# A transformer block on eight cores: a reordered opening, the small parameters loaded through ScalarE's queue, and late attention scores written through five PSUM banks in turn

## The edit

- The loads of `tok` and `params` are issued by ScalarE's queue instead of being the first two issues of SyncE's queue.
- TensorE's opening has a new order: the second pair of transposes (`turn_own(2)`) stands before `ada_product(1)`, filler transposes (`keep_warm`, now 5 each time) stand in four places instead of one (6), and three of the first projection pieces stand before later steps of the `W_ada` product.
- VectorE makes the small bias vectors earlier, `parts_own(0)` before `modulation(1)`, the low part of the first Wk (before on GpSimd) and all four low parts of Wv (before, two on GpSimd). The statistics and normalisation of the other half of x are interleaved with the low parts of q and k in a new order, and ScalarE follows it.
- Half steps 24 to 29 take their score tiles in turn from five banks, `ps_x` and the four `ps_s`, and start when three of the four reads of the step before are done.
- From half step 28 on, ScalarE copies the turned reciprocals (`rb_out`) ahead of the exponential and no longer behind it.

```diff
--- before.py
+++ after.py
...
 ADA_W = DH
-WARM_X, WARM_ADA = 58, 6
+WARM_X, WARM_ADA = 58, 5
 KB = 1024
...
     xT_ready, xfull_done, x_hi, x_lo = (sem(n) for n in ("xT_ready", "xfull_done", "x_hi", "x_lo"))
-    wv_hi, wv_lo, wv_late_lo, v_mm, v_done = (sem(n) for n in ("wv_hi", "wv_lo", "wv_late_lo", "v_mm", "v_done"))
+    wv_hi, wv_lo, v_mm, v_done = (sem(n) for n in ("wv_hi", "wv_lo", "v_mm", "v_done"))
     wq_scaled, wq_hi, wk_hi, wq_lo, wk_lo = (sem(n) for n in ("wq_scaled", "wq_hi", "wk_hi", "wq_lo", "wk_lo"))
...
     FIRST_O = UNITS - NT
-    OUTPUT_AT = {2 * FIRST_O + 6: 0, 2 * FIRST_O + 8: 1}
+    OUTPUT_FIRST = 2 * FIRST_O + 6
+    OUTPUT_AT = {OUTPUT_FIRST: 0, OUTPUT_FIRST + 2: 1}
+    ROTATED = range(2 * FIRST_O, OUTPUT_FIRST)
+    def score_bank(g, j):
+        if g not in ROTATED:
+            return ps_s[j]
+        return (ps_x, *ps_s)[(GH * (g - ROTATED.start) + j) % (GH + 1)]
...
-            sp.dma_start(tok_i[:], io["tok"]).then_inc(cond_loaded, 16)
-            sp.dma_start(small["params"][:], io["params"]).then_inc(cond_loaded, 16)
             load_x(0)
...
-            low_wk(0)
-            for kt in range(KT // 2, KT):
-                pool.wait_ge(wv_hi, kt + 1)
-                pool.tensor_tensor(wv[1][:, kt], wv_raw[:, kt], wv[0][:, kt].bitcast(F32), ALU.subtract).then_inc(wv_late_lo, 1)
             for s in range(STEPS):
...
                 for kt in range(KT):
-                    if i == 0 and kt < KT // 2:
+                    if i == 0:
                         pe.wait_ge(wv_lo, kt + 1)
-                    elif i == 0:
-                        pe.wait_ge(wv_late_lo, kt + 1 - KT // 2)
                     for x, y in SPLIT:
...
                     pe.wait_ge(x_lo, 2 * KT)
+                elif g in ROTATED:
+                    if g == ROTATED.start:
+                        pe.wait_ge(proj_lo, NG * PROJ)
+                    pe.wait_ge(max_done if half == 0 else half_done, GH * (un if half == 0 else un + 1) - 1)
                 else:
...
                         rows = slice(j * DH, (j + 1) * DH)
-                        mm = pe.matmul(ps_s[j][:], qp[a % 2][x][rows, qcols], kp[a % 2][y][rows, kcols], start=(n == 0), stop=(n == TERMS - 1))
+                        mm = pe.matmul(score_bank(g, j)[:], qp[a % 2][x][rows, qcols], kp[a % 2][y][rows, kcols], start=(n == 0), stop=(n == TERMS - 1))
                 mm.then_inc(qk_done, 1)
...
             keep_warm(WARM_ADA)
+            turn_own(2)
             ada_product(1)
-            turn_own(2)
+            keep_warm(WARM_ADA)
             ada_turn(1)
+            keep_warm(WARM_ADA)
             ada_product(2)
+            keep_warm(WARM_ADA)
+            project_first(1, 0)
+            project_first(0, 0)
             ada_turn(2)
-            project_first(1, 0)
             ada_product(3)
-            project_first(0, 0)
+            project_first(1, 1)
+            project_first(0, 1)
             ada_turn(3)
-            for kt in range(1, KT):
+            for kt in range(2, KT):
                 project_first(0, kt)
...
+            def low_first_wk():
+                dve.wait_ge(wk_hi, 1)
+                dve.tensor_tensor(wqk[1][:, 1], wqk_raw[:, 1], wqk[0][:, 1].bitcast(F32), ALU.subtract).then_inc(wk_lo, 1)
             def low_first_wq():
...
             stats_x(0)
+            dve.tensor_scalar(bqs[:], bq, SC, None, ALU.mult).then_inc(bqs_done, 1)
+            dve.tensor_scalar(bada1[:, :, 0], bada[:, 0:KT], 1.0, None, ALU.add)
+            dve.tensor_copy(bada1[:, :, 1], bada[:, KT:2 * KT]).then_inc(bada_done, 1)
+            dve.wait_ge(bada_done, 1)
             dve.wait_ge(cexp_done, 1)
...
             normalise_x(1)
-            dve.tensor_scalar(bqs[:], bq, SC, None, ALU.mult).then_inc(bqs_done, 1)
-            dve.tensor_scalar(bada1[:, :, 0], bada[:, 0:KT], 1.0, None, ALU.add)
-            dve.tensor_copy(bada1[:, :, 1], bada[:, KT:2 * KT]).then_inc(bada_done, 1)
-            dve.wait_ge(bada_done, 1)
...
             modulation(0)
+            parts_own(0)
             modulation(1)
-            parts_own(0)
+            low_first_wk()
             low_first_wq()
+            parts_own(1)
             modulation(2)
-            parts_own(1)
             parts_own(2)
...
             parts_own(3)
-            for kt in range(KT // 2):
+            for kt in range(KT):
                 low_wv(kt)
+            stats_x(2)
             low_proj(0)
-            stats_x(2)
+            normalise_x(2)
             stats_x(3)
-            normalise_x(2)
+            low_proj(1)
             normalise_x(3)
-            low_proj(1)
             add_bv(0)
...
                     dve.wait_ge(mask_added, s + 1)
-                    dve.tensor_tensor_reduce(row[s % RING][:, keys], ps_s[j][:], row[s % RING][:, keys], -1.0, 3.0e38, ALU.add,
+                    dve.tensor_tensor_reduce(row[s % RING][:, keys], score_bank(g, j)[:], row[s % RING][:, keys], -1.0, 3.0e38, ALU.add,
                                              ALU.min, half_max[:, j:j + 1]).then_inc(half_done, 1)
...
                     dve.wait_ge(half_done, s + 1)
-                    dve.tensor_tensor_reduce(row[s % RING][:, keys], ps_s[j][:], row[s % RING][:, keys], -1.0, half_max[:, j:j + 1], ALU.add,
+                    dve.tensor_tensor_reduce(row[s % RING][:, keys], score_bank(g, j)[:], row[s % RING][:, keys], -1.0, half_max[:, j:j + 1], ALU.add,
                                              ALU.min, negmax[:, s:s + 1]).then_inc(max_done, 1)
...
                 if n == PROJ + 1:
-                    act.wait_ge(wv_lo, KT // 2)
-                    act.wait_ge(wv_late_lo, KT // 2)
+                    act.wait_ge(wv_lo, KT)
                 act.activation(part_of(n, 0), proj_bank(n), ACT.Identity, bias=bias_of(n)).then_inc(proj_hi, 1)
...
+            act.dma_start(tok_i[:], io["tok"]).then_inc(cond_loaded, 16)
+            act.dma_start(small["params"][:], io["params"]).then_inc(cond_loaded, 16)
             act.wait_ge(ang_ready, 1)
...
             ada_out(0)
+            full_own(0)
             ada_out(1)
             high_wk(0)
-            full_own(0)
             high_wq(0)
+            full_own(1)
             ada_out(2)
-            full_own(1)
             full_own(2)
...
             high_proj(1)
-            root_x(2)
-            root_x(3)
-            for m in range(NK // 2, NK):
-                normal_x(m)
+            for i in range(2, 4):
+                root_x(i)
+                normal_x(2 * i)
+                normal_x(2 * i + 1)
             turn_mask(0)
...
                 if half == 0 and w1 is not None:
+                    if g > WO_AT:
+                        rb_out(weighted_unit(g))
                     exponential(GH * w1 + 2)
-                    if weighted_unit(g) is not None:
+                    if weighted_unit(g) is not None and g <= WO_AT:
                         rb_out(weighted_unit(g))
...
+            rb_out(UNITS - 2)
             exponential(STEPS - 2)
-            rb_out(UNITS - 2)
             high_context(UNITS - 3)
```

## What the kernel has to compute

```python
emb = silu(sin_emb(timestep)) @ W_ada + b_ada
scale, shift = split(emb[:, None, :], 2, axis=-1)
x = ln(src) * (1.0 + scale) + shift
q, k, v = heads(x @ Wq + bq), heads(x @ Wk + bk), heads(x @ Wv + bv)
scores = einsum('bhqd,bhkd->bhqk', q / sqrt(32), k) + attention_bias
probs = softmax(where(src_mask, -inf, scores))
x = x + merge(einsum('bhqk,bhkd->bhqd', probs, v)) @ Wo + bo
h = ln(x) * g2 + beta2
y = x + gelu2(h @ W1 + b1) @ W2 + b2          # gelu2(x) = x * sigmoid(1.702 x)
# then each group of four channels (y0, y1, y2, y3) is rotated:
#  y0*ct + y1*st, -y0*st + y1*ct, y2*cp + y3*sp, -y2*sp + y3*cp
```

## The kernel as it stood

| what | us |
|---|---|
| median of 3 runs | 331.14 (330.57 to 331.26) |
| the profiled execution's own time | 333.92 |
| span of its slowest core (core 4) | 332.1 |
| spans of the other cores | 327.1 to 331.3 |
| TensorE busy | 312.4 (94%) |
| VectorE busy | 222.1 (67%) |
| ScalarE busy | 217.3 (65%) |
| GpSimd busy | 170.6 (51%) |
| mean granted TensorE clock, core 4 | 0.986 |
| mean granted TensorE clock, other cores | 0.982 to 0.997 |

### Profiler output for the unedited kernel

One profiled execution on the slowest core, in us unless ns is written; L12 is line 12 of the kernel. 1 busy time (PEld: TensorE's weight loads), 2 busy tenths in 40 slices (PEclk: granted clock), 3 DMA queues, 4 the chain that ended last, 5 costly groups with the idle time before them and its releaser, 6 DMA issues.

```text
span 332.1 us, 7453 instructions; the slowest of 8 cores (327.1 to 332.1 us)
## 1 busy us (share of the span) xinstructions
PE 312.4 (94%) x2848; PEld 247.1 (74%) x2848; DVE 222.1 (67%) x546; ACT 217.3 (65%) x400; POOL 170.6 (51%) x110
## 2 busy tenths in 40 slices
PE   7789999899999999999989897889999999999993
PEld 7558877677777777777767676678998888888872
DVE  3679467668777787777888873735744647655567
ACT  1475965689777998777988996587445364534420
POOL 1013799989889899879997595006001110100000
PEclk9999999999999999999999997979999999999998
DMA  6999990596767978678788994503002323210003
GB/s 126 280 339 276 314 324 23 175 234 194 194 199 186 288 203 230 191 196 203 215 228 199 359 128 136 194 3 128 0 2 63 100 92 109 80 65 0 1 2 126
DMA packets 15444, 53.20 MB, mean 160 GB/s; under 512 B 1968, under 2 KB 1968, under 8 KB 15280
## 3 DMA queue, kind: packets, MB, share of 16 engines
q1 hardware_dynamic: 15408, 52.72, 55.6%
HBM read 51.67 MB, written 1.05 MB: 159 GB/s over the span
## 4 chain that ended last, share of the span: by engine, by line
PE 75%; DVE 6%; ACT 6%; issue 6%; DMA 4%; SPq 1%; DVEq 0%; ACTq 0%
PE ps_pT L476 14%; PE ps_s L651 11%; PE ps_ctx L503 8%; PE ps_s L464 7%; PE ps_x L418 7%; PE ps_pT L642 6%; DMA ada<-in_W_ada 4%; PE ps_x L642 3%; ACT row L1104 3%; PE ps_ctx L642 3%; PE ps_x L527 3%; PE ps_x L430 3%; PE ps_pT L430 2%; PE ps_ctx L430 2%; DVE out_sb L963 1%
## 5 line engine op out<-in xcount | busy, mean ns | idle before, releaser
L378 POOL TENSOR_TENSOR row<-row,maskneg 128x1024 f32<-128x1024 f32 x64 | 136.3, 2153 | 22.1 <-DMA row<-in_bias 15.4
L1104 ACT ACTIVATE row<-row,negmax 128x1024 f32<-128x1024 f32 x64 | 73.8, 1153 | 3.4 <-DVE negmax L852 2.7
L476 PE MATMUL ps_pT<-ident,row 128*128 128x128 f32 x512 | 72.4, 283 | 1.5 <-ACT probT L687 0.9
L476 PEld LDWEIGHTS ps_pT<-ident,row 128*128 128x128 f32 x512 | 56.8, 144 | 16.2 <-issue 13.3
L687 ACT COPY probT<-ps_pT 128x512 f32<-128x512 f32 x80 | 45.3, 585 | 25.5 <-PE ps_pT L476 24.5
L852 DVE CUSTOM_DVE_ANT_0 row<-ps_s,row,half_max 128x512 f32<-128x512 f32 x64 | 45.0, 742 | 11.9 <-PE ps_s L464 11.9
L848 DVE CUSTOM_DVE_ANT_0 row<-ps_s,row 128x512 f32<-128x512 f32 x64 | 41.5, 687 | 8.1 <-PE ps_s L464 7.4
L651 PE MATMUL ps_s<-w_part,u 128*128 128x512 f32 x192 | 46.2, 390 | 0.4 <-DVE u L983 0.2
L651 PEld LDWEIGHTS ps_s<-w_part,u 128*128 128x128 f32 x192 | 35.8, 188 | 8.3 <-DVE u L983 1.0
L503 PE MATMUL ps_ctx<-probT,vst 128*32 128x128 f32 x1024 | 35.8, 280 | 4.6 <-ACT rbT L1120 2.8
L503 PEld LDWEIGHTS ps_ctx<-probT,vst 128*32 128x32 f32 x1024 | 27.0, 111 | 10.2 <-issue 10.1
(11 more groups left out here) (159 smaller groups left out, 414.1 us busy)
## 6 DMA issues: line engine op xcount, KB each, us to landing
row<-in_bias SPq DMA_DIRECT2D x64, 512.0 KB, 5.5
w_raw<-in_W SPq DMA_DIRECT2D x16, 512.0 KB, 3.8
xin<-in_x SPq DMA_DIRECT2D x4, 512.0 KB, 11.6
ada<-in_W_ada SPq DMA_DIRECT2D x4, 512.0 KB, 11.3
wqk_raw<-in_wqk SPq DMA_DIRECT2D x4, 512.0 KB, 9.9
wv_raw<-in_Wv SPq DMA_DIRECT2D x1, 1024.0 KB, 15.5
wo_raw<-in_Wo SPq DMA_DIRECT2D x4, 256.0 KB, 8.6
out<-out_sb SPq DMA_DIRECT2D x4, 256.0 KB, 2.0
```

Of the source, the lines that this page charges most:

```text
L378: pool.tensor_tensor(row[s % RING][:], row[s % RING][:], maskneg[:, un % NT, :], ALU.add).then_inc(mask_added, 1)
L476: tr = pe.transpose(ps_pT[half][:, m * P:(m + 1) * P], row[s % RING][:, kt * P:(kt + 1) * P], ident[:])
L1104: act.activation(row[s % RING][:], row[s % RING][:], ACT.Exp, scale=-1.0, bias=negmax[:, s:s + 1], accum_out=rowsum[:, un % 2, j:j + 1]).t ...
```

## A guess before measuring

TensorE was taken to bound the kernel nearly everywhere. Gains of 1.0 + 1.9 + 0.8 + 0.4 = 4.1 us, less 1.3 us for ScalarE and GpSimd, left 2.8 us and 328.3 us, range 326.2 to 330.9.

## Measured

The kernel now needs 2.1% more time.

The kernel after takes 337.87 us (median of 4 runs, 336.7 to 339.8), the kernel before 331.08 us beside it. The ratio is 1.0209, with a 95% interval of 1.0165 to 1.0253: slower by 6.8 us, where 2.8 us faster was forecast.

What follows compares the result with a forecast made beforehand.

Steps and rivals of the forecast that it cites:

- the opening's gain of 1.0 us: Opening: later loads start 0.8 us earlier without two issues on SyncE's queue, plus 0.2 us from fillers and moved projection pieces.
- the strongest way to the other side: Opening: parameters land later, VectorE's low parts hold first projections up by 2 us, late gain is eaten: 333 us.
- the slower outcome: Whole kernel: the chance of 0.10 that the change makes it slower, against 0.80 faster and 0.10 within 0.2%.
- TensorE has no slack behind the opening: From the opening to the late stage: TensorE has work back to back, so the opening's 1.0 us should reach the end.
- The late gain: Late attention: 1.9, 0.8 and 0.4 us from shorter waits and the clock, with 1.3 us taken off.
- the wait for the copied reciprocals: Late attention, product with v: waits 2.4 us in three pieces behind an exponential; copying first should take about 1.9 us.
- the scores' wait for their banks: Late attention: scores wait 1.0 us for the last bank read; starting after three of four reads should take 0.8 us.
- 0.4 us from the clock: Late attention, after the longest wait: granted clock 0.68 loses 1.6 us in one 5 us stretch; 0.4 us counted.
- 1.3 us for ScalarE and GpSimd: Late attention: both fully busy at 195 to 200 us, so part of the gain becomes waits; 1.3 us taken off.
- the forecast for the late part: Late attention: 1.9, 0.8 and 0.4 us gained less 1.3 us, 1.8 us net.

## Review

### Why the kernel became 6.8 us slower instead of 2.8 us faster

**The main cause is the late arrival of the small parameters.** The change moves their two loads from the head of SyncE's queue to ScalarE's queue, so that they start at the same time as the big loads of x and `W_ada`. The parameters then land 6.6 to 9.1 us after their issue, core by core, instead of 1.9 to 3.4 us. VectorE's and ScalarE's work on the condition vector, and TensorE's first product with `W_ada` behind it, start 4.9 us later on core 5, which both traces have, and TensorE's 3.2 us later in the mean of the eight cores. Moving these two lines alone, in the kernel before, made it take 339.6 us (1.0246 of before, 1.018 to 1.0312). Moving them back alone, in the kernel after, gave 332.0 us (1.0023, 0.9987 to 1.0059).

**Why they are late.** With the big loads held back until the parameters had landed, the same loads on the same queue of ScalarE took 1.9 to 2.9 us. Issued on SyncE's queue behind two loads of x they took 5.4 to 7.4 us, and VectorE had them at 7.5 to 9.5 us, against 7.8 to 10.3 us in the changed kernel (one run each). So the queue is not to blame: 22.5 KB in 288 packets shared 16 DMA engines with the 1.73 MB that the big loads moved in the first 10 us. This fits the Trainium skill, page "DMA: Bandwidth & Descriptors", section "Issuing engines are not separate DMA queues": transfers run on the same 16 engines and interleave, whichever engine issued them. The same page, section "Queues, rings and completion order", says that each DMA engine takes turns between its queues packet by packet. The trace agrees as far as it goes: in each stretch of 2 us from 2 to 10 us both queues moved packets on core 5 (82, 76, 93 and 37 of ScalarE's, 100, 102, 73 and 178 of SyncE's); the order on a single engine is not shown.

**The step of the forecast that failed** was the opening's gain of 1.0 us: two issues of 0.38 and 0.42 us leave the head of SyncE's queue, so everything starts 0.8 us earlier. In its place the opening lost 6.5 us in the mean of the cores, up to the first product of v. SyncE's first load did start 0.9 us earlier (0.72 instead of 1.63 us), and on core 5 the last piece of `W_ada` landed 0.8 us earlier (18.14 instead of 18.93 us), but nothing waited for it any more. What the sum lacked was a term for what the moved loads then compete with. The forecast named late parameters as the strongest way to the other side, yet gave them and a busier VectorE 2 us together, and the slower outcome a chance of 0.10. The parameters' landing was hidden before: on core 5 VectorE had them at 3.1 us and the product started at 11.55 us, with 0.2 us of wait for `W_ada`. The slack was smaller than the delay. The chain from the parameters to the product (angles, sine, exponential with its table load of 1.28 us) takes 6.2 us after the change, so by that estimate a landing past about 5.3 us (11.55 less 6.2) delays it.

**More was lost than the wait.** On core 5 the first product with `W_ada` is 4.9 us later, the first product of v 8.7 us. After waiting 6.2 us TensorE ran with a granted clock of 0.50, which is 1.2 GHz, at 15 to 20 us; before, it was 1.00. Eight transposes took 1.97 us instead of 1.11 us, eight pieces of the `W_ada` product 1.08 instead of 0.64 us. Five groups of work took 2.5 us more than their like in the kernel before. Three more groups of fillers in the new order added 1.8 us, and TensorE's waits in this stretch were 0.4 us shorter. The kernel after and the one with the loads put back differ in the two loads alone, so their profiled executions split the loss, in the mean of eight cores: the first product with `W_ada` is 3.4 us later (14.7 against 11.3 us), and the stretch from there to the first product of v is 3.0 us longer (19.1 against 16.1 us), of which 0.4 us are waits. The other 2.5 us go with the clock, which was at 1.2 GHz for 7.1 us of that stretch against 0.4 us; this share is an estimate from one execution of each. The Trainium skill, page "TensorE: Matmul & The Clock Gate", section "Part 1: The HAM clock gate", says that the low clock is the state of rest and activity lifts it. The fall behind the wait agrees; but with the parameter loads alone moved, one core was busy for all of 20 to 25 us and its clock stayed at 0.50 until 37.3 us. Whether this share can be had back while the parameters are late stays open: with the first fillers 3.5 us longer the time was 337.5 us, and the clock still fell to between 0.50 and 0.74.

**The step that held:** TensorE has no slack behind the opening. The 8.7 us at the first product of v are 8.7 us at the first scores and still 7.7 us in the MLP.

**The late gain was sized too high.** The forecast took 1.9 us from the wait for the copied reciprocals, 0.8 us from the scores' wait for their banks and 0.4 us from the clock, less 1.3 us for ScalarE and GpSimd. With the late part alone on the kernel before, these two waits did fall, from 4.9 to 1.0 us on one core. But TensorE then waited for the copies of the turned rows and for VectorE to finish the context of the unit before (`cn`), 4.1 us where it had been 1.2 us; that is where most of the gain went. Net that core won 1.6 us, and the mean of all cores 0.7 us, where the forecast for the late part was 1.8 us net. The time of the slowest core did not move measurably (0.9991, 0.9963 to 1.0019), and a profile suggests why: the time belongs to whichever core is disturbed. There a core that waited for `W_ada` and then ran at a low clock began its first product of v at 30.7 us, up to 5.4 us behind the others.

**The reordered opening did not make the kernel faster.** With the parameters at the head again, the kernel with all the rest of the change took 332.0 us, the one with the late part alone 331.5 us. In the first of these, waits for `W_ada` were left on three of eight cores, where all eight had one before, and less of the opening ran at 1.2 GHz (0.4 us between the first product with `W_ada` and the first of v in the mean, against 2.6 us before). But four groups of five fillers instead of one of six are work for TensorE: on cores that stayed at full clock that stretch, less its waits, is 14.3 to 14.4 us in the new order and 12.6 to 12.8 us in the old one. The means of the cores' spans, 327.9 and 326.8 us with a standard error of 0.2 us for their difference, say that the new order costs about 1 us; its parts were not tried one by one.

### What to carry to other kernels

A small load that heads a long chain belongs in front of the big ones, and alone: what counts is what is in flight when it is issued, not which queue it stands in. Before moving a load off a queue to save an issue of 0.4 us, compute the slack of its consumers' whole chain, and price the load's landing beside the bulk traffic, not as it was measured at the queue's head. With eight cores and the slowest one setting the time, a gain of 0.7 us in the mean can leave the time unchanged while single cores lose several us to late loads.

### What was new of the hardware

- Two loads of 22.5 KB together landed 1.9 to 3.4 us after the issue of the second when they went ahead of the big loads, and 5.4 to 9.5 us after it beside or behind them.
- TensorE's granted clock fell to between 0.50 and 0.54 at 15 to 20 us on every core, behind 2.6 to 6.2 us of idle time between the last filler and the first product with `W_ada`. In the kernel before with only the parameter loads moved, it stayed at 0.50 until 37.3 us on one core although TensorE was busy in all of 20 to 25 us.
- On single cores a gap of 1.9 or 2.9 us that no semaphore explains opened in the middle of the product with v near 200 us (1.9 us in the kernel before, 2.9 us with the parameters put back; gaps of 0.2 to 1.4 us like it stand in other runs). Its cause is not known.
